# Row-maxima loads issued ahead of the next batch's rows, router pieces at the end of step 0, and another order in the last layer norm

## The chip, the core and the metric

The kernel runs on one core of one Trainium2 chip. The metric is the device time of one launch in microseconds (us). TensorE (PE) does the matrix products, VectorE (DVE), ScalarE (ACT) and GpSimd (Pool) the elementwise work, and SyncE (SP) issues most of the DMAs. Each engine takes its instructions strictly in the order in which the program writes them, and waits for the others on semaphores.

## What is computed

The reference, cut to what matters here (B = 8 batches, T = 512 tokens, D = 256, H = 16 heads):

```python
qkv = x @ qkv_w.T + qkv_b
attn = softmax(where(causal, -inf, q k^T * scale)) ; seq_out = attn @ v
# a causal memory per head, read by line coordinates, gives `gated`
y = (seq_out + gated * (x @ memv_w.T + memv_b)) @ out_w.T + out_b
x1 = layernorm(x + y)
top2, gates = top_k(x1 @ wr + br, 2), softmax over the two    # 4 experts
f = sum over the two of gate * (expert(x1) - c_expert + sum of all c)
out = layernorm(x1 + f)
```

## The kernel before

**The pipeline over batches.** Step i works on three batches at once: it projects the queries and keys of batch i+1 and finds the row maxima of batch i's scores, does scores, exponentials, values and memory of batch i-1, and the output projection, layer norm, routing and scatter of batch i-2. The order of the pieces within a step is a table, `stages_of_a_step()`; each engine runs its own share of it (`run`). Steps 0 and 1 are written out, 2 to 5 are a loop of two, 6 to 8 are written out again (`schedule`). After them comes the feed-forward part over tiles of routed rows (557 to 944 us), and last the second layer norm.

**Row maxima.** The softmax subtracts each row's maximum inside the score product itself: the negated maxima stand as one extra row of the query tile (`q_st`, printed as arena_a). The path is: PE forms 20 pieces of scores for half the heads (L1449), DVE takes each piece's maxima (L2090), PE transposes them (L1464), ACT writes them to `max_row` (L1190), and SP moves that row with two DMAs into the query tile (L693, `max_rows_in`). The scores of that half (L1409) wait for these DMAs. Half 0 of batch i is found in step i and its scores are the first thing PE does in step i+1; half 1 is begun as `ahead_maxima` at the end of step i and finished in step i+1.

**Rows of the next batch.** Queries and keys of batch i+1 go to DRAM in another layout (L681, `rows_to_dram`, 8 DMAs), and from there into the tiles that the maxima and scores read (L604 to L608, `rows_from_dram`, 10 DMAs for each half). Half 0's loads wait until the rows are out and until score piece 19 of the step has read the old contents, half 1's wait for piece 39, the last of the step. The normalised rows of batch i-2 go to `sums` (L668, `store`), which waits for ACT's last block of them (L1121). All of these come from SP's one stream.

**Step 0.** It has no scores yet: queries, 20 + 3 maxima pieces, and three `router` pieces (PE L1517; L1523; L1528 and L1530) that fold the output projection into the router's weights, each followed by a few small operations of DVE (L1747 to L1751; L1754; L1756, L1757 and the splits after them). Step 1 begins with 64 products (L1553) for the experts' output at zero, and then score piece 0.

**The last layer norm.** 32 blocks of 128 rows and 3 kept ones, in groups (`GROUPS`): blocks 8 to 15, 16 to 23, 0 to 7, 24 to 31, kept. For groups 0, 1, 3 and 4 DVE takes statistics (L2334, L2342), for group 2 ACT sums and squares (L1265, L1274). ACT's `seed` (L1281, L1283) and DVE's `deviations` (L2358 to L2367) give the scale; then ACT (L1289), Pool (L1049) and DVE (L2373) scale the blocks that `SCALED_BY` gives to 'a', 'p' and 'd', four blocks to a unit. SP stores the units in the order `UNITS_STORED` (L822), and when all have landed Pool scatters the three kept blocks (L1055).

The order of SP before, in a step from 1 on:

```python
if t:
    b = i - 2
    store(b, par)
...
if ab and before_end(i, 1):
    rows_to_dram(i + 1)
    ...
    rows_from_dram(i + 1, 1 - par, 0)
...
if ab:
    if later(i, 1):
        max_rows_in(i, par, 0)
    if before_end(i, 1):
        rows_from_dram(i + 1, 1 - par, 1)
```

Of the kernel before, what the change touches and what calls it, by code (L numbers as in the profile page):

```python
# [51 lines left out]
GROUPS = [(8, 16), (16, 24), (0, 8), (24, BLOCKS), (BLOCKS, BLOCKS + KEPT_BLOCKS)]  # L52
SUMMED_BY_ACT, KEPT_GROUP = 2, 4
UNIT = 4
UNITS_STORED = (2, 3, 4, 0, 5, 1, 6, 7)
SCALED_BY = {0: "aaaa", 1: "aaaa", 2: "pppp", 3: "pppp", 4: "ppdp", 5: "ppdp", 6: "aapd", 7: "aapd", 8: "dada"}
CHUNK = 1024
CHUNKS = 4

# [119 lines left out]
def attention_and_ffn(nc, x_tok, x_tr, w_proj, qk_bias, v_bias, mem_bias, gate_bias, mem_scale, iter_mix, decay_logits, w_out,  # L179
                      w_out_by_out, out_bias, out_bias_cols, w_route, b_route, w_1, b_1, w_2, b_2, out):  # L180
    ctx = ExitStack()
    with ctx:
# [298 lines left out]
        block = ctx.enter_context(nc.Block())  # L481

        stages = stages_of_a_step()
        first_stages = [s for s in stages if s[0] == "queries"] + [s for s in stages if s[0] != "queries"]
        tail_stages = stages_of_the_tail()

        def run(mine, i, ab, c, t):
# [46 lines left out]
        def blocks_for(engine, g):  # L534

            return [n for n in range(*GROUPS[g]) if SCALED_BY[n // UNIT][n % UNIT] == engine[0]]

# [57 lines left out]
        def before_end(i, n):  # L595

            return not isinstance(i, int) or i + n < B
# [13 lines left out]
        def _(sp):  # L611
# [53 lines left out]
            def store(b, par):  # L665

                sp.wait_ge(x1_done, n_of(4 * b + 4))
                sp.dma_start(sums[bass.ds(value(b * T), T), :].rearrange("(c p) d -> p c d", p=P), res_of[par][:, :, 0:D]).then_inc(x1_out_s, 16)  # L668
# [20 lines left out]
            def max_rows_in(b, par, half_no):  # L689

                sp.wait_ge(mrow_done, n_of(2 * b + half_no + 1))
                for p in range(2):
                    sp.dma_start(q_st[par][64 * p + 48:64 * p + 49, JH * half_no:JH * half_no + JH, :].rearrange("o j (c t) -> o (j c) t", t=P),  # L693
                                 max_row[:, half_no, p, :]).then_inc(mrow_in, 16)

            def rows_from_dram(a, par, m):

                if later(a, 2):
                    sp.wait_ge(st_ready, n_of(40 * (a - 2) + 20 * m + 20))
                if m == 0:  # L700
                    for n in range(4):
                        sp.wait_ge(rows_out[n], n_of(32 * a + 32))
                n_of.stand(a)
                for p in range(2):
                    rows_of_heads(sp, par, m, p)
# [9 lines left out]
            def step(i, par, ab, c, t):  # L715
                if isinstance(i, int) and i == B:
                    sp.wait_ge(order_done, 1)
                    for p in range(E):
                        expert_at.append(sp.value_load(order_i[0:1, p:p + 1], min_val=0, max_val=E - 1))
                    sp.wait_ge(st_ready, 40 * (B - 1))  # L720
                    for m in (0, 1):
                        load_weights(m)
                if ab:
                    if before_end(i, 2):
                        sp.wait_ge(xlo_done, n_of(i + 2))
                        n_of.stand(i)
                        load_x(value(i + 2))
                if c:
                    max_rows_in(i - 1, 1 - par, 1)
                if t:  # L730
                    b = i - 2
                    store(b, par)
                if ab and not later(i, 1):
                    router_weights_in()
                    decays_out()
                    max_rows_in(i, par, 0)
                    decays_in()
                if ab and before_end(i, 1):
                    rows_to_dram(i + 1)
                    if not later(i, 1):  # L740
                        const_row_of_keys(1)
                    rows_from_dram(i + 1, 1 - par, 0)
                if isinstance(i, int) and i == B:
                    sp.wait_ge(z_done, 4 * (B - 1))
                    load_weights(2 * E - 1)
                    sp.wait_ge(ln_ready, 4 * B)
                    sp.wait_ge(xlo_done, B)
                    for m in range(4):
                        sp.wait_ge(rows_out[m], 32 * B)
                    sp.wait_ge(c_out, 16 * E)  # L750
                    sp.dma_start(b2_all, bass.AP(tensor=b_2.tensor, offset=0, ap=[[0, P], [D, E], [1, D]])).then_inc(base_in, 16)
                    sp.dma_start(base, bass.AP(tensor=c_rows.tensor, offset=0, ap=[[0, P], [D, E], [1, D]])).then_inc(base_in, 16)
                    sp.wait_ge(scattered, 128 * (B - 2))
                    sp.wait_ge(fill_out, 16 * (E + 1))
                    sp.wait_ge(table_done, 3)
                    load_rows(0, 0)
                    load_rows(1, 1)
                    sp.wait_ge(cs_ready, 6 * B)
                    for m in (5, 6):
                        load_weights(m)  # L760
                if ab:
                    if later(i, 1):
                        max_rows_in(i, par, 0)
                    if before_end(i, 1):
                        rows_from_dram(i + 1, 1 - par, 1)
                    if not later(i, 1):
                        constants_out()
# [291 lines left out]
        def _(act):  # L1059
# [200 lines left out]
            def sums_of(g):  # L1260

                first, end = GROUPS[g]
                for n in range(first, end):
                    act.wait_ge(fin_in[home_of(n)], 16)
                    act.activation(fin(n), fin(n), ACT.Identity, accum_out=sum_f[:, 0, n:n + 1]).then_inc(square_done, 1)  # L1265
                act.wait_ge(square_done, end - first)
                act.activation(sum_f[:, 0, first:end], sum_f[:, 0, first:end], ACT.Copy, scale=-1.0 / D).then_inc(square_done, 1)
# [8 lines left out]
            def seed(g):  # L1276

                first, end = GROUPS[g]
                at = g + 1
                act.wait_ge(fin_var, at)  # L1280
                act.activation(rs_f[:, 2, first:end], rs_f[:, 0, first:end], ACT.Ln).then_inc(fin_seed, 1)  # L1281
                act.wait_ge(fin_seed, 2 * at - 1)
                act.activation(rs_f[:, 1, first:end], rs_f[:, 2, first:end], ACT.Exp, scale=-0.5).then_inc(fin_seed, 1)  # L1283
# [5 lines left out]
                    act.activation(fin(n), fin(n), ACT.Identity, bias=shift_f[:, n:n + 1], scale=rs_f[:, 1, n:n + 1]).then_inc(scaled_act, 1)  # L1289

            act.preload_act_table_set("natural_log_exp_and_others")
            sums_of(SUMMED_BY_ACT)
            seed(0)
            squares_of(SUMMED_BY_ACT)
            seed(1)
            seed(2)
            scaled(2)
            seed(3)
# [371 lines left out]
        def _(dve):  # L1670
# [705 lines left out]
            bias_for(0, 0)  # L2376
            ffn_schedule(dve, tile, lambda: dve.wait_ge(table_done, 9))
            deviations(0)
            statistics(16, 24)
            aggregates(1)  # L2380
            statistics(24, 28)
            squares_in(2)
            deviations(1)
            deviations(2)
            scaled(1)
            statistics(28, 32)
            aggregates(3)
            kept_rows()
            statistics(BLOCKS, BLOCKS + KEPT_BLOCKS)
# [51 lines left out]
```

## Time and profile before

| what | value |
|---|---|
| median of 3 runs | 991.99 us (992.4, 991.99, 986.04) |
| profiled execution, its own time | 986.83 us |
| its span, first to last instruction | 984.6 us |
| mean granted TensorE clock | 0.956 |
| busy share: PE, DVE, ACT, Pool | 91%, 74%, 60%, 43% |

The profiled execution is one launch, 2.2 us longer than its span and 5.16 us below the median. The granted clock is 1.00 at 2.4 GHz and 0.50 at 1.2 GHz; a value between means that the stretch holds some of both. Everything below is read from that one execution.

### The profile page before, as it was taken

Reading aid. Unit: us, or ns where it says so; the run is one execution under the profiler, and the core shown is the slowest. Engines: PE = TensorE matmul, PEld = TensorE weight load, DVE = VectorE, ACT = ScalarE, POOL = GpSimd, SP = SyncE. Lnnn points to the kernel's source line nnn. Section 1 sums busy time; section 2 is a strip of 40 time slices with the busy share of each in tenths; the row PEclk is TensorE's granted clock in tenths of the full one; section 3 lists DMA queues with packets and bytes.
Section 4 is the critical chain, followed back from the end, with each engine's and each line's share of the span. In section 5 each row is a group of like instructions: output and inputs, shape, how many; then the busy total and the mean of one; then the engine's idle time right before and its main releaser. Section 6 shows DMA issues by size and latency. Waiting matters only on the chain. (4 is left out here: it accounts for less than half of the span.)

```text
span 984.6 us, 26319 instructions
## 1 busy us (share of the span) xinstructions
PE 892.8 (91%) x7836; PEld 662.7 (67%) x7837; DVE 731.3 (74%) x2701; ACT 588.9 (60%) x1357; POOL 427.0 (43%) x413
## 2 busy tenths in 40 slices
PE   4899999898998999999999599999999999999960
PEld 1355756556666566575666388798889789988850
DVE  5657899796897997989998787675657755555564
ACT  4157465563564655746557588766687566666663
POOL 7338066363553654645546414332322522322333
PEclk9699999998999999999999799999999999999985
DMA  6766104306025041050224442232323333332365
GB/s 190 244 200 190 34 24 134 84 22 177 24 72 125 23 150 47 27 170 1 71 105 149 151 120 45 48 52 45 49 45 66 85 53 55 48 50 44 45 203 177
DMA packets 60502, 89.72 MB, mean 91 GB/s; under 512 B 8797, under 2 KB 49905, under 8 KB 59345
## 3 DMA queue, kind: packets, MB, share of 16 engines
q1 hardware_dynamic: 44772, 60.74, 20.8%
q0 software_dynamic: 13728, 21.90, 11.6%
q10 hardware_dynamic: 1876, 5.51, 1.7%
q8 instruction: 66, 1.08, 0.5%
q14 instruction: 60, 0.48, 0.2%
HBM read 52.53 MB, written 35.47 MB: 89 GB/s over the span
## 5 line engine op out<-in xcount | busy, mean ns | idle before, releaser
L1168 ACT ACTIVATE arena_b<-st 128x512 f32<-128x512 f32 x320 | 180.8, 596 | 93.1 <-PE st L1411 91.2
L2090 DVE CUSTOM_DVE_ANT_0 junk<-sm,mask_ts 128x512 bf16<-128x512 f32 (+3 forms) x512 | 221.4, 484 | 16.2 <-PE sm L1449 14.9
L1010 POOL DMA_INDIRECT sums<-arena_b x64 | 111.8, 1747 | 259.0 <-DVE arena_b L2314 249.0
L2276 DVE TENSOR_TENSOR arena_b<-arena_b 128x256 f16<-128x256 f32 (+1 forms) x280 | 111.7, 411 | 92.7 <-ACT arena_b L1250 89.5
L1409 PE MATMUL st<-arena_a 128*128 128x384 f16 (+3 forms) x512 | 127.9, 303 | 17.4 <-DMA arena_a<-max_row 14.3
L1612 PE MATMUL st<-arena_b,arena_a 128*128 128x256 f16 (+1 forms) x840 | 112.0, 270 | 13.9 <-DVE arena_b L1970 12.2
L1449 PE MATMUL sm<-arena_a 128*128 128x512 f16 (+3 forms) x512 | 117.0, 310 | 1.7 <-DVE maxes L2090 1.0
L1612 PE MATMUL sm<-arena_b,arena_a 128*128 128x256 f16 (+1 forms) x840 | 112.0, 270 | 0.0
L1625 PE MATMUL pv<-arena_a,arena_b 128*128 x816 | 111.6, 273 | 0.0
L1625 PE MATMUL sm<-arena_a,arena_b 128*128 x792 | 108.8, 273 | 0.0
L1246 ACT ACTIVATE arena_b<-sm,arena_b 128x256 f32<-128x256 f32 (+1 forms) x140 | 65.5, 468 | 63.1 <-PE sm L1612 48.6
L1246 ACT ACTIVATE arena_b<-st,arena_b 128x256 f32<-128x256 f32 (+1 forms) x140 | 65.3, 467 | 63.3 <-PE st L1612 53.7
L1612 PEld LDWEIGHTS st<-arena_b,arena_a 128*128 x840 | 79.7, 98 | 25.2 <-issue 15.4
L1411 PE MATMUL st<-mask_st,ident_b 128*128 128x128 bf16 x512 | 95.1, 220 | 0.0
L1409 PEld LDWEIGHTS st<-arena_a 128*128 128x128 f16 x512 | 51.0, 100 | 60.6 <-issue 21.0
L907 POOL DMA_INDIRECT slots<-res,slot_i x64 | 64.0, 1001 | 54.9 <-DVE slot_i L2079 37.5
L1612 PEld LDWEIGHTS sm<-arena_b,arena_a 128*128 x840 | 80.9, 99 | 10.2 <-issue 0.2
L1625 PEld LDWEIGHTS pv<-arena_a,arena_b 128*128 128x128 f16 x816 | 79.1, 98 | 9.5
L1625 PEld LDWEIGHTS sm<-arena_a,arena_b 128*128 128x128 f16 x792 | 76.6, 98 | 9.1
L1429 PE MATMUL pv<-arena_b 128*32 128x512 f32 (+3 forms) x1024 | 80.5, 438 | 0.0
L1358 PE MATMUL ms<-arena_b 128*128 128x212 f16 (+2 forms) x576 | 74.6, 279 | 0.0
L1449 PEld LDWEIGHTS sm<-arena_a 128*128 128x128 f16 x512 | 42.6, 100 | 34.8 <-DVE maxes L2090 18.9
(386 smaller groups left out, 1708.5 us busy)
## 6 DMA issues: line engine op xcount, KB each, us to landing
arena_b<-slots SPq DMA_DIRECT2D x32, 260.0 KB, 2.7
arena_a<-w SPq DMA_DIRECT2D x8, 1024.0 KB, 7.2
arena_b<-x_tr SPq DMA_DIRECT2D x8, 512.0 KB, 3.9
q_rows<-arena_b SPq DMA_DIRECT2D x32, 128.0 KB
k_rows<-arena_b SPq DMA_DIRECT2D x32, 128.0 KB
res<-x_tok POOLq DMA_DIRECT2D x8, 512.0 KB, 6.0
sums<-res SPq DMA_DIRECT2D x8, 512.0 KB, 3.4
arena_a<-q_rows SPq DMA_DIRECT2D x30, 128.0 KB
```

The costliest lines, as they stand in the source:

```text
L1010: pool.indirect_dma_start(sums, bass.IndirectOffsetOnAxis(ap=token_now[:, 1 - par, m:m + 1], axis=0), y_out[1 - par][:, m, :], None, compu ...
L1168: act.activation(probs[:, q, :], st_ps[piece % 2][:, :], ACT.Exp, scale=SCORE_SCALE).then_inc(exp_done, 1)
L1246: act.activation(g_32[:, hc % 4, 0:rows], u_bank(hc)[:, 0:rows], ACT.Gelu, bias=b1_now[:, par, hc:hc + 1], scale=1.0 / W_SCALE).then_inc(g ...
L1358: last = pe.matmul(out, xs[b_par][:, kc, shift:shift + P], ws[:, kc, cols:cols + n_cols], start=start and kc == 0 and n == 0, stop=stop an ...
L1409: pe.matmul(out[:, at:at + width], ks[:, h % 2, h // 2, s * P:(s + 1) * P], qs[:, h // 2, s * P:T], start=m == 0, stop=False, skip_group_c ...
L1411: last = pe.matmul(out[:, at:at + P], ident_b[:, :], mask_st[:, :], start=False, stop=True, skip_group_check=True)
L1429: last = pe.matmul(out[32 * hl:32 * hl + 32, s * P:T], v_aug[:, s, 4 * g + hl, :], probs[:, slot, col:col + width], start=cls == 0, stop=c ...
L1449: last = pe.matmul(sm_ps[n % 3][:, at:at + width], qs[:, j, tile * P:(tile + 1) * P], ks[:, p, j, 0:width], start=m == 0, stop=True, skip_ ...
L1612: last = pe.matmul(u_bank(hc)[:, 0:rows_in_tile(t)], w_by_expert[:, up_expert, at:at + P], xs[par][:, kc, 0:rows_in_tile(t)], start=kc == ...
L1625: last = pe.matmul(y_ps[1 - par][:, m * D:(m + 1) * D], gs[1 - par][:, hc, m * P:(m + 1) * P], w_by_expert[:, down_expert, at + lo * CHUNK ...
L2090: last = dve.tensor_tensor_reduce(junk[:, n % 3, at:at + width], sm_ps[n % 3][:, at:at + width], mask_ts[:, T - width:T], 1.0, NEG, ALU.ad ...
L2276: dve.tensor_tensor(g_lo[par][:, hc, 0:rows], g_32[:, hc % 4, 0:rows], g_hi[par][:, hc, 0:rows], ALU.subtract).then_inc(hid_done, 1)
```

## The change

Three edits, no arithmetic changed.

1. **SP's order.** From step 1 on, the two DMAs of half 0's maxima come before the ten loads of the next batch's half 0, not after them; and the store of batch i-2 comes after the eight DMAs that take the next batch's rows out, not before them.
2. **Step 0.** The three router pieces come last in the step on PE and DVE.
3. **Last layer norm.** ACT does group 0's seed and its blocks before group 2's sums, and group 1's seed before group 2's squares; DVE takes a share of group 0, and does group 1's deviations and blocks in the midst of group 3's statistics; the blocks are given out anew, and the fifth and fourth units of the store order change places.

```diff
-UNITS_STORED = (2, 3, 4, 0, 5, 1, 6, 7)
-SCALED_BY = {0: "aaaa", 1: "aaaa", 2: "pppp", 3: "pppp", 4: "ppdp", 5: "ppdp", 6: "aapd", 7: "aapd", 8: "dada"}
+UNITS_STORED = (2, 3, 4, 5, 0, 1, 6, 7)
+SCALED_BY = {0: "apap", 1: "apap", 2: "apda", 3: "dpap", 4: "pdpd", 5: "pdpd", 6: "aapd", 7: "aapd", 8: "dada"}
...
-        first_stages = [s for s in stages if s[0] == "queries"] + [s for s in stages if s[0] != "queries"]
+        first_stages = [s for s in stages if s[0] == "queries"] + [s for s in stages if s[0] not in ("queries", "router")] + [("router", n) for n in range(3)]
...
                 if c:
                     max_rows_in(i - 1, 1 - par, 1)
-                if t:
-                    b = i - 2
-                    store(b, par)
...
                     if not later(i, 1):
                         const_row_of_keys(1)
-                    rows_from_dram(i + 1, 1 - par, 0)
+                        rows_from_dram(i + 1, 1 - par, 0)
+                if t:
+                    b = i - 2
+                    store(b, par)
...
                     if later(i, 1):
                         max_rows_in(i, par, 0)
+                        if before_end(i, 1):
+                            rows_from_dram(i + 1, 1 - par, 0)
                     if before_end(i, 1):
                         rows_from_dram(i + 1, 1 - par, 1)
...
+            seed(0)
+            scaled(0)
             sums_of(SUMMED_BY_ACT)
-            seed(0)
+            seed(1)
             squares_of(SUMMED_BY_ACT)
-            seed(1)
             seed(2)
...
             deviations(0)
+            scaled(0)
             statistics(16, 24)
             aggregates(1)
-            statistics(24, 28)
+            statistics(24, 26)
+            deviations(1)
+            scaled(1)
+            statistics(26, 28)
             squares_in(2)
-            deviations(1)
+            statistics(28, 30)
             deviations(2)
-            scaled(1)
-            statistics(28, 32)
+            statistics(30, 32)
             aggregates(3)
```

SP's stream in step 1, the first step in which its order changes, the change against the kernel before (`q_rows` and `k_rows` are the next batch's rows, `max_row` the maxima):

```order
 L681 DMA k_rows<-arena_b 8x16x512 x4
-L604 DMA arena_a<-q_rows 32x2048
-L605 DMA arena_a<-q_rows 16x2048
...
-L608 DMA arena_a<-k_rows 32x2048
-L693 DMA arena_a<-max_row 1x16x128 x2
+L693 DMA arena_a<-max_row 1x16x128 x2
+L604 DMA arena_a<-q_rows 32x2048
+L605 DMA arena_a<-q_rows 16x2048
...
+L608 DMA arena_a<-k_rows 32x2048
```

The pair of maxima DMAs has moved ahead of the whole block of ten row loads; the same holds in steps 2 to 6.

The stream of PE in step 0 before, from the first maxima to the second router piece (`st<-w_r` are the router's products, `sm<-arena_a` maxima pieces):

```order
L1449 MATMUL sm<-arena_a 128x512 x2
L1517 MATMUL st<-w_r,one_of_d 128x4 x2
L1449 MATMUL sm<-arena_a 128x384
L1449 MATMUL sm<-arena_a 128x128
...
L1458 MATMUL st<-ident,o_t 128x16
L1523 MATMUL st<-w_r,t 128x4 x4
L1449 MATMUL sm<-arena_a 128x256 x2
```

And the same engine now, at the end of step 0 (three lines of code were added above, so L1449 is L1452 here, L1464 is L1467, L1517 is L1520, L1553 is L1556):

```order
L1452 MATMUL sm<-arena_a 128x256 x2
L1467 MATMUL sm<-ident,maxes 16x128 x2
L1452 MATMUL sm<-arena_a 128x512 x2
L1452 MATMUL sm<-arena_a 128x384
L1452 MATMUL sm<-arena_a 128x128
L1520 MATMUL st<-w_r,one_of_d 128x4 x2
L1526 MATMUL st<-w_r,t 128x4 x4
L1531 MATMUL st<-w_r,out_b_cols 128x4
L1533 MATMUL st<-w_o,v_b 128x4
...
L1556 MATMUL pv<-outer,gb 32x256
```

All maxima pieces, the transposes and the three pieces ahead now stand before the first router product, and the router's three products stand one behind the other just before L1553 (now L1556).

ACT's stream in the last layer norm before (`o_t` holds blocks 0 to 7, `outer` blocks 8 to 19):

```order
L1291 ACT_TABLE_LOAD
L1265 ACTIVATE o_t,arena_b<-o_t 128x256 x8
L1267 ACTIVATE arena_b<-arena_b 128x8
L1281 ACTIVATE arena_b<-arena_b 128x8
L1283 ACTIVATE arena_b<-arena_b 128x8
L1274 ACTIVATE pts,arena_b<-o_t,arena_b 128x256 x4
```

And ACT's now (L1265 is L1267 here, L1281 and L1283 are L1283 and L1285, L1289 is L1291):

```order
L1293 ACT_TABLE_LOAD
L1283 ACTIVATE arena_b<-arena_b 128x8
L1285 ACTIVATE arena_b<-arena_b 128x8
L1291 ACTIVATE outer<-outer,arena_b 128x256 x3
L1267 ACTIVATE o_t,arena_b<-o_t 128x256 x8
L1269 ACTIVATE arena_b<-arena_b 128x8
L1283 ACTIVATE arena_b<-arena_b 128x8
L1285 ACTIVATE arena_b<-arena_b 128x8
L1276 ACTIVATE pts,arena_b<-o_t,arena_b 128x256 x4
```

A seed and three scaled blocks of group 0 now stand ahead of the sums, and group 1's seed between the sums and the squares.

## Rows read from the trace of the kernel before

**Rows 1.** Waits of PE: engine, line, waited for; total us, times, longest.

```profile
PE st L1409 <- DMA arena_a<-max_row: 14.3, 6, 3.5
```

**Rows 2.** Timeline of PE: start us, us, instruction, [idle before <- releaser].

```profile
432.87 0.39 PE L1409 MATMUL st<-arena_a 128*128 128x512 f16 x1 [0.90 <-DMA arena_a<-max_row]
...
491.51 0.39 PE L1409 MATMUL st<-arena_a 128*128 128x512 f16 x1
```

**Rows 3.** Windows: stretch, us, busy (count) of PE, PEld, DVE, ACT, POOL; clock, DMA, GB/s.

```profile
111.62:172.18 60.56, 60.22 (x541) 39.40 (x537) 55.32 (x219) 36.19 (x83) 29.62 (x27) 1.00 0.24 73
175.44:235.98 60.54, 60.20 (x537) 39.41 (x537) 52.78 (x211) 35.70 (x82) 33.12 (x32) 1.00 0.29 83
239.48:302.36 62.88, 62.82 (x537) 40.68 (x537) 52.71 (x211) 35.71 (x82) 33.10 (x32) 0.95 0.25 75
305.46:367.19 61.73, 61.67 (x537) 40.36 (x537) 52.75 (x211) 35.70 (x82) 32.31 (x31) 0.97 0.30 82
370.44:431.97 61.53, 61.52 (x537) 40.37 (x537) 52.78 (x211) 35.68 (x82) 33.09 (x32) 0.97 0.24 75
```

**Rows 4.** Timelines of DVE, ACT, SP and PE around the end of step 2.

```profile
145.84 1.40 DVE L1728 SCALAR_TENSOR_TENSOR arena_b<-ms,qk_b,arena_b 128x512 f16<-128x512 f32 x2
...
155.34 0.43 SPq L668 DMA_DIRECT2D sums<-res  x1
...
166.56 0.34 SPq L604 DMA_DIRECT2D arena_a<-q_rows  x1
...
166.73 0.36 ACT L1190 ACTIVATE max_row<-sm 16x256 f16<-16x256 f32 x1
...
170.70 2.05 SPq L693 DMA_DIRECT2D arena_a<-max_row  x2
...
202.63 0.38 PE L1449 MATMUL sm<-arena_a 128*128 128x512 f16 x1
```

**Rows 5.** Timelines of ACT and SP near the end of step 7.

```profile
486.12 0.36 ACT L1190 ACTIVATE max_row<-sm 16x256 f16<-16x256 f32 x1
...
486.50 1.15 SPq L693 DMA_DIRECT2D arena_a<-max_row  x2
```

**Rows 6.** The maxima DMAs by their line, L693, all 32 of them.

```profile
DMA to landing us min/median/max: 1.6/1.9/4.4
```

**Rows 7.** Windows in steps 0 and 1, columns as in group 3.

```profile
21.60:26.80 5.20, 5.19 (x12) 1.58 (x12) 3.34 (x11) 0.69 (x1) 4.55 (x15) 0.50 0.92 230
26.80:33.63 6.83, 3.42 (x16) 1.23 (x15) 3.63 (x8) 2.06 (x3) 6.29 (x26) 1.00 1.02 275
33.63:49.44 15.81, 15.28 (x57) 7.70 (x57) 12.69 (x64) 0.36 (x3) 0.00 (x0) 0.50 0.61 225
49.44:56.22 6.78, 6.78 (x72) 3.01 (x71) 3.12 (x15) 0.37 (x1) 0.00 (x0) 0.66 0.48 116
```

**Rows 8.** Timelines of PE and DVE in step 0.

```profile
33.63 0.99 PE L1517 MATMUL st<-w_r,one_of_d 128*128 128x4 f32 x4 [3.27 <-POOL token L894]
...
34.66 0.16 DVE L1747 TENSOR_TENSOR w_r<-w_r,st 128x8 f32<-128x8 f32 x1 [2.01 <-PE st L1517]
...
38.29 0.17 DVE L1754 COPY w_o<-st 128x8 f32<-128x8 f32 x1 [1.69 <-PE st L1523]
...
49.30 0.08 DVE L2090 DVE_READ_ACCUMULATOR2_ANT maxes<- 128x1 f32 x1
...
51.24 0.64 PE L1553 MATMUL pv<-outer,gb 128*32 128x256 f32 x1
```

**Rows 9.** Timelines of ACT, DVE and SP in the last layer norm.

```profile
951.37 0.42 ACT L1265 ACTIVATE o_t<-o_t 128x256 f32<-128x256 f32 x1 [6.97 <-DMA o_t<-sums]
...
955.29 0.17 DVE L2358 TENSOR_TENSOR arena_b<-arena_b 128x8 f32<-128x8 f32 x1 [1.93 <-ACT arena_b L1283]
...
962.47 4.04 ACT L1289 ACTIVATE o_t<-o_t,arena_b 128x256 f32<-128x256 f32 x8 [1.13 <-DVE arena_b L2365]
...
970.22 0.37 SPq L822 DMA_DIRECT2D out<-mv_odd  x1
```

## The prediction

> **What bounds the kernel now.** I read the windows by step first. Between its first and last products a step of the loop keeps PE busy for 60.20 of 60.54 us, with DVE at 52.8, ACT at 35.7 and Pool at 33 [rows 3]. Inside a step PE is therefore the bound, and whatever another engine gains there is worth nothing. The time that can be won lies between the steps. The list of PE's waits says where: the score products L1409 waited 14.3 us in six places for the DMAs of the row maxima [rows 1]. Set the ends of the windows against the next starts: 172.18 to 175.44, 235.98 to 239.48, 302.36 to 305.46, 367.19 to 370.44 [rows 3], and 431.97 to 432.87 [rows 2, 3]. These are 3.26, 3.50, 3.10, 3.25 and 0.90, together 14.0 us, all at the ends of steps 2 to 6; the other 0.3 is a sixth wait elsewhere, which the change leaves. At the end of step 7 the same product starts without a wait [rows 2].
>
> The same windows show a second price. The two steps with the clock at 1.00 took 60.56 and 60.54 us; the three with it at 0.95 to 0.97 took 62.88, 61.73 and 61.53 with the same 537 or so products [rows 3]. A wait of some 3 us was followed by a stretch at 1.2 GHz three times in four, and that cost 2.34, 1.19 and 0.99 us, together 4.5.
>
> **Part 1: SP's order.** What ends the wait is read from the timelines at the end of step 2 [rows 4]. ACT has written the maxima at 166.73 + 0.36 = 167.09. SP began the ten row loads at 166.56, half a us before, and issues nothing else until they are through: the maxima go out at 170.70, for 2.05 us. PE would have wanted them at 172.18 [rows 3]. Where no row loads stand ahead, at the end of step 7, ACT ends at 486.48 and SP issues at 486.50, for 1.15 us [rows 5]; PE does not wait there [rows 2]. A maxima DMA lands 1.6 to 4.4 us after issue, 1.9 in the middle [rows 6].
>
> After the change the two DMAs go at 167.1, end their issue at 168.3 and land at about 170.2 in the middle case. PE wants them at 172.18, so 2 us are spare and the wait goes whole: five times, -14.0 us. With the slowest landing, 4.4, it is 172.7, half a us late at each of five ends: -11.5. What is late next at that point? Nothing that PE needs: the score product has its queries and keys from the step before.
>
> What pays for it: the ten row loads, moved behind two issues, start at some 168.3 instead of 166.56 and end by 172.4. Half 1's loads wait for the step's last scores in any case. The first maxima of the next batch use half 0 at about 202.6 [rows 4], 30 us later, so the delay of 2 us is covered. If that cover were gone, every us late would cost PE one us a step. The store, moved behind the eight DMAs that take the rows out, costs nothing: it left at 155.34 because it waits for ACT's last normalised block, while the last queries and keys were done by DVE at 147.2 [rows 4]. The eight DMAs, queued behind the store until now, can go some 8 us earlier, and have that time before the store's own wait ends. By that too the row loads would have been clear of the maxima; either edit of SP alone would do most of this part.
>
> The clock: with no wait ahead of L1409 I take all 4.5 us as won, since the step from 111.62, which began without a wait for the maxima (none of the six in [rows 1] lies there), was at 1.00 throughout [rows 3]. The lower bound of this gain is zero, if the 1.2 GHz stretches have another cause; the step from 175.44 had its wait and yet no fall, so a wait is not enough by itself. Part 1: -18.5 us, which is all that these rows hold; -11.5 at the other end.
>
> **Part 2: step 0.** Before, PE stands for 3.27 us at the first router product, waiting for Pool's constants, and DVE for 2.01 and 1.69 us on the products of the router [rows 8]. The clock, which had risen at about 26.8 after 5.2 us of dense products, is at 0.50 in the whole stretch 33.63 to 49.44 [rows 7]. The maxima pieces go at DVE's pace and the last ends at 49.38 [rows 8]. Without the two waits, and without some 0.9 us of DVE's small router steps and of a piece that PE gave late behind them, they end 4.6 us earlier, at 44.8. Then follow, one behind the other, PE's transposes and the three pieces ahead (1.4 us at 1.2 GHz), the first router product with DVE's steps behind it (1.0 + 0.6), the second (1.9 + 0.2), the third (1.7): 44.8 + 6.8 = 51.6, against 51.24 before for the start of L1553 [rows 8]. So the maxima win 4.6 us and the router's chain, no longer spread among them, gives it back. All then hangs on the clock. If it stays low, as it was, L1553 starts 0.4 us later and step 1 begins some 0.5 us later than at 56.22; if it rises only 4.6 us after L1553 starts, it is 1.1 us later (before, a mean of 0.66 over the 6.78 us from 49.44 is 4.6 us at 0.50 and 2.2 at 1.00 [rows 7]). If the clock, high at 30 us, never falls, the router's chain is 2 us shorter and L1553's 64 products take 3.4 us instead of the 5.0 up to 56.22 that they took partly at 1.2 GHz: step 1 begins at 53.3, -2.9 us.
>
> I take +0.5. In the stretch at 0.50 PE's rows fill 15.28 of 15.81 us at 1.2 GHz [rows 7] and the clock did not come back; the same pieces, fed at DVE's pace, fill about half of that time at 2.4 GHz, and no row here shows the clock held over so little. Against it: the low stretches that I see begin at a wait of some 3 us of PE, and the change takes away the one at 33.63.
>
> The Trainium skill, "TensorE: Matmul & The Clock Gate", bears on this from two sides. Its section "Part 1: The HAM clock gate" has the gate throttle again after the array has stood idle, by which the clock would stay up here and the sum be 966.6; "A second HAM failure mode: psum-queue depth-cycling" describes a kernel whose short idle gaps between groups of products were enough to make the clock swing, which is what DVE's pace would do to PE here, and gives 970.0. The trace has falls behind long waits and no stretch like this one, so it shows neither.
>
> **Part 3: the last norm.** Group 0's statistics are ready when ACT begins the sums at 951.37, but its seed stands behind them, so DVE gets it only at 955.29 [rows 9]. With the seed first, DVE does without its wait of 1.93 us, begins at 953.4, and after four small operations of 0.2 us group 0 is ready at about 954.2. But then ACT does three blocks of group 0 (0.5 us each, by the 4.04 us for 8 [rows 9]) before the sums: these start near 955.8, 4.4 us later than at 951.37, and group 2's chain moves with them. ACT gets back four of the eight blocks of group 2 (2.0 us) and the seed. Followed through DVE, group 3's deviations come at 969.4 instead of 968.1 and the last store, issued at 970.22 [rows 9], at 971.4: +1.2. The end of the kernel hangs on that store, since the scatter of the kept blocks waits for all of them. Bounds: +2.2 if ACT's turn is longer by one wait, -0.6 if the last store, with less traffic ahead, lands quicker by what the others show. Pool and DVE, now with a share of group 0, are off this path.
>
> **Sum.** The profiled execution: 986.83 - 14.0 - 4.5 + 0.5 + 1.2 = 970.0 us. The median of the runs before is 5.16 above it, with one run of three below it. Which runs are longer I can't see; the varying piece that the trace does show is the fall of the clock behind the waits (1.0 to 2.3 us for each, present at three of five), and this goes with the waits. So I take 970 for the median too.
>
> **Rivals.**
> (a) The clock stays up in step 0: -2.9 instead of +0.5, 966.6. For it: the low stretch in step 0 and the three in the loop each begin at a wait of 3 us, and none such is left between 21.6 and 51. Against it: the half-empty PE.
> (b) The 5.2 us between the median and the profiled execution have another cause and stay, or the stretches at 1.2 GHz come back behind some other gap (4.5): 975. For it: the wait before 175.44 had no fall, so waits do not explain the clock alone.
> (c) Another wait takes the place of the one removed: the maxima land at the slow end because the eight row DMAs and the 512 KB store are now nearer ahead of them in the same queue. At 4.4 us, half a us is lost at each end; if the clock also falls there, 970 + 2.5 + 4.5 = 977; with 1.5 us lost, 982. Against it: the rows out from 147 and the store at 155 are long landed by 167.
> (d) Slower than before: half 0's loads, now last of three in SP's stream, come so late that PE waits for them at the first maxima of the next batch. The place is the piece at 202.6; the price is 1 us per us, at five steps. To pass 992 each must wait 4.4 us, that is the loads land 30 + 4 us later than I reckon. It would need SP held at a wait for the maxima, with PE in turn waiting for the rows. Nothing in the rows points to it.
> That the edit does nothing can't be: the order of SP's stream is fixed by it.
>
> **How the numbers follow.** Chances: my forecast (970) 0.43; (a) 0.33; (b) 0.14; (c) 0.07; (d) 0.03. The range runs from 963 ((a) with the last norm at its lower bound is 964.8, and a fall of the clock that is not in the profile, won too, some 2 more) to 978 ((b), and the mild form of (c)). One per cent of 991.99, 9.9 us, is about what a measurement of this kernel tells from no change: within 982.1 to 1001.9 lie the hard end of (c) and the near end of (d). Faster 0.93, same 0.05, slower 0.02.
>
> **What would show it.** In the trace after: no wait of L1409 at the ends of steps 2 to 6, SP issuing the maxima within 0.1 us of ACT's end, and steps of 60.5 us at clock 1.00; the first score product of step 1 at 56.7 (or 53.3 under (a)) with the clock between 31 and 50 us telling which; the last store issued 20.0 us after the load that ACT's sums wait for has landed (before, 970.22 - 951.37 = 18.85). I'd be wrong if PE waits for rows or for maxima at the step ends, or if the clock falls in the steps without a wait.

## The result and the profile after

The changed kernel takes 979.53 us in the median of 4 runs (976.08 to 981.03), the kernel before 992.18 us (986.04 to 992.4): a ratio of 0.9882 with a 95% interval of 0.9835 to 0.9929, that is 12.7 us less where 22 were forecast. The profiled execution took 976.08 us, its span is 974.1 us, 10.5 below the 984.6 of before.

The list of PE's waits in the changed kernel (engine, line, waited for; total us, times, longest us; L1409 is L1412 now) answers to [rows 1]:

```profile
PE st L1615 <- DVE arena_b L1973: 12.3, 2, 11.7
...
PE st L1412 <- issue: 4.5, 1, 4.5
...
PE ms L1361 <- ACT pts L1160: 2.3, 2, 1.9
```

No product waits for the maxima any more. But two rows are new: one of 4.5 us at the same line L1412, put down to nothing that the profile shows ("issue"), and one of 2.3 us for ACT. The timeline of several engines, at the ends of steps 2 and 3 and at the beginning of step 6 (to set beside [rows 2, 4]), shows where they are:

```profile
167.00 0.36 ACT L1192 ACTIVATE max_row<-sm 16x256 f16<-16x256 f32 x1
167.38 1.22 SPq L693 DMA_DIRECT2D arena_a<-max_row  x2
172.39 0.39 PE L1412 MATMUL st<-arena_a 128*128 128x512 f16 x1
...
237.43 0.61 PE L1412 MATMUL st<-arena_a 128*128 128x512 f16 x1 [4.48 <-issue]
...
363.01 0.80 POOL L899 DMA_DIRECT2D res<-x_tok  x1 [3.85 <-DMA slots<-res,slot_i]
371.40 0.20 ACT L1157 ACTIVATE sg<-ms 128x16 f32<-128x16 f32 x1 [2.83 <-DMA res<-x_tok]
371.98 1.43 PE L1361 MATMUL ms<-arena_b 128*128 128x64 f16 x12 [1.94 <-ACT pts L1160]
```

At the end of step 2 all goes as forecast: SP issues the maxima 0.02 us after ACT's end, and PE starts step 3 without a wait. At the end of step 3, where the loop of two steps jumps back to its head, PE stands longer than before, 4.48 us against 3.50 (235.98 to 239.48 in [rows 3]); the maxima had been issued at 227.88. And in step 6 ACT waits 2.83 us for the tokens that Pool loads (`res<-x_tok`), and PE then 1.94 us for ACT. The windows of steps 2 to 6, columns as in [rows 3], from first product to first product:

```profile
111.89:172.39 60.50, 60.15 (x542) 39.40 (x538) 55.26 (x219) 36.17 (x83) 29.61 (x27) 1.00 0.26 76
172.39:232.95 60.56, 60.22 (x541) 39.41 (x537) 55.71 (x219) 36.16 (x83) 33.15 (x32) 1.00 0.33 90
237.43:299.89 62.46, 62.41 (x537) 40.34 (x538) 52.60 (x211) 35.67 (x82) 32.30 (x31) 0.96 0.26 73
299.89:360.38 60.49, 60.15 (x541) 39.42 (x538) 55.51 (x219) 36.17 (x83) 33.09 (x32) 1.00 0.34 89
360.38:424.39 64.01, 61.77 (x541) 40.52 (x538) 55.55 (x219) 36.01 (x83) 33.16 (x32) 0.97 0.30 79
```

Three of the five steps have the 60.5 us that was forecast for all. The other two lose, beside their waits of 4.48 and 1.94 us, 2.0 and 1.6 us to a clock at 0.96 and 0.97: 10.0 us in all. From ACT's maxima of step 1 to those of step 7 the profiled runs differ by 379.89 - 371.71 = 8.2 us, where 18.5 were forecast. The rest of the 10.5 lies mainly behind: from ACT's maxima of step 7 to PE's last wait for work, a stretch that holds the feed-forward part and that no edit touches, the changed kernel's profile takes 464.1 us and that of before 466.9. It differs by some us from run to run, and this 464.1 is the shortest of all fourteen profiles here (the others 465.6 to 470.9, 468.1 in the middle).

Step 0 in the changed kernel, in windows from the first maxima piece to the start of step 1 [rows 7]:

```profile
29.34:34.35 5.01, 2.88 (x18) 1.26 (x16) 4.46 (x19) 1.05 (x4) 2.46 (x23) 0.99 1.03 361
34.35:44.22 9.87, 7.91 (x23) 1.60 (x23) 9.81 (x48) 0.00 (x0) 0.00 (x0) 0.50 0.87 318
44.22:51.33 7.11, 6.29 (x26) 5.20 (x27) 2.58 (x12) 0.37 (x1) 0.00 (x0) 0.50 0.51 118
51.33:56.58 5.25, 5.25 (x65) 2.43 (x65) 1.12 (x7) 0.00 (x0) 0.00 (x0) 0.67 0.92 309
```

The maxima end at 44.2, the 64 products start at 51.33 and step 1 at 56.58 (forecast 44.8, 51.6, 56.7), with the clock at 1.2 GHz from 34.3 us on, until 54.7. Last, ACT and SP in the last norm (L1289 is L1291, L1265 is L1267) [rows 9]:

```profile
943.36 1.58 ACT L1291 ACTIVATE outer<-outer,arena_b 128x256 f32<-128x256 f32 x3 [1.71 <-DVE arena_b L2370]
944.85 0.40 ACT L1267 ACTIVATE o_t<-o_t 128x256 f32<-128x256 f32 x1
...
960.64 0.37 SPq L824 DMA_DIRECT2D out<-mv_odd  x1
```

From the end of PE's last wait for work (953.41 before, 942.69 now) to the last store's issue it is 16.8 us before and 17.95 now, the forecast's 1.1 us more; but the last store lands after 3.21 instead of 3.84 us, the scatter follows, and from that same point to the end of the span it is 31.2 us before and 31.4 now. The sign that was named for this part came out: 20.0 us from the landing of the load that ACT's sums wait for (940.64) to that store's issue.

### The profile page after: what moved, and what is told of

The parts are those of the page before. It is cut to its first block and busy times, and to the rows that moved or that the text cites. A ratio compares the mean times of both kernels' runs of the same rounds, so it can differ in the third digit from the quotient of the medians.

```text
span 974.1 us, 26323 instructions
## 1 busy us (share of the span) xinstructions
PE 888.2 (91%) x7836; PEld 660.1 (68%) x7837; DVE 733.4 (75%) x2705; ACT 587.0 (60%) x1356; POOL 422.6 (43%) x410
## 5 line engine op out<-in xcount | busy, mean ns | idle before, releaser
L1012 POOL DMA_INDIRECT sums<-arena_b x64 | 108.6, 1696 | 259.5 <-DVE arena_b L2317 249.5
L1412 PE MATMUL st<-arena_a 128*128 128x384 f16 (+3 forms) x512 | 127.2, 302 | 7.6 <-issue 4.5
L1452 PE MATMUL sm<-arena_a 128*128 128x512 f16 (+3 forms) x512 | 117.0, 309 | 4.0 <-DVE maxes L2093 3.1
L1412 PEld LDWEIGHTS st<-arena_a 128*128 128x128 f16 x512 | 50.9, 99 | 50.0 <-issue 16.4
L1452 PEld LDWEIGHTS sm<-arena_a 128*128 128x128 f16 x512 | 42.2, 99 | 37.6 <-DVE maxes L2093 21.8
```

Source lines behind the costliest of these rows:

```text
L1012: pool.indirect_dma_start(sums, bass.IndirectOffsetOnAxis(ap=token_now[:, 1 - par, m:m + 1], axis=0), y_out[1 - par][:, m, :], None, compu ...
L1412: pe.matmul(out[:, at:at + width], ks[:, h % 2, h // 2, s * P:(s + 1) * P], qs[:, h // 2, s * P:T], start=m == 0, stop=False, skip_group_c ...
L1452: last = pe.matmul(sm_ps[n % 3][:, at:at + width], qs[:, j, tile * P:(tile + 1) * P], ks[:, p, j, 0:width], start=m == 0, stop=True, skip_ ...
```

## The experiments

Theory 1: SP's order took away the maxima wait, and what is missing was taken by two waits that had lain under it: PE's jump to the head of the loop, and the token load, to which PE now comes some 3 us earlier and which has half 0's row loads beside it. Rivals: the other two edits lost it; or rows and maxima still wait for each other in a way that the records do not name. All twelve runs, each in 6 timed runs (8 for the written-out kernel before), in three sets with a kernel before of their own (e1 to e4, e5 to e8, e9 to e12; medians compare directly within a set):

| run | median us | kernel before | ratio, 95% interval |
|---|---|---|---|
| e1 SP's two edits | 976.56 | 990.31 | 0.9853 (0.9819 to 0.9888) |
| e2 store edit alone | 974.89 | 990.31 | 0.9837 (0.9801 to 0.9873) |
| e3 maxima edit alone | 976.62 | 990.31 | 0.9866 (0.9831 to 0.9902) |
| e4 whole change, loop written out | 976.48 | 990.31 | 0.9862 (0.9825 to 0.99) |
| e5 SP's edits and router | 978.11 | 989.01 | 0.9897 (0.9854 to 0.994) |
| e6 SP's edits and last norm | 975.16 | 989.01 | 0.9888 (0.9845 to 0.993) |
| e7 store edit, loop written out | 966.5 | 989.01 | 0.9783 (0.9745 to 0.982) |
| e8 kernel before, loop written out | 976.02 | 989.01 | 0.9889 (0.9853 to 0.9925) |
| e9 store edit, half 1 loaded later | 973.15 | 989.22 | 0.9842 (0.9803 to 0.988) |
| e10 whole change again | 979.78 | 989.22 | 0.989 (0.9851 to 0.993) |
| e11 e7 and router | 969.07 | 989.22 | 0.979 (0.9755 to 0.9826) |
| e12 e7 and last norm | 966.29 | 989.22 | 0.9772 (0.9735 to 0.981) |

**SP's edits, together and alone (e1 to e3).** e1 is the change without the router and norm edits. e2 has only

```diff
-                if t:
-                    b = i - 2
-                    store(b, par)
...
                     rows_from_dram(i + 1, 1 - par, 0)
+                if t:
+                    b = i - 2
+                    store(b, par)
```

and e3 only

```diff
-                    rows_from_dram(i + 1, 1 - par, 0)
+                        rows_from_dram(i + 1, 1 - par, 0)
...
                         max_rows_in(i, par, 0)
+                        if before_end(i, 1):
+                            rows_from_dram(i + 1, 1 - par, 0)
```

> Only SP's two edits; step 0 and the last norm as before. Theory 1 (all of the gain comes from SP's order, and what is missing of it was taken by two other waits at the step ends, PE's return to the head of the loop and the load of the next tokens): 979 us, the same as the whole change within 2 us, with a wait of 4 to 5 us at the end of step 3 that is not for the maxima. Rival (SP's order gives the 18.5 us that was forecast, and the other two edits lose 6 of them): 973 to 974 us.

> Only the store behind the eight DMAs that take the rows out; the row loads of half 0 still stand ahead of the maxima, but can go some 12 us earlier. Theory 1: no wait for maxima at any step end, and since half 0's loads have left the step ends, the wait at the head of the loop is shorter than 4.5 us and the wait for the token load goes: 974 to 977 us. Rival (the return to the loop's head costs its 4.5 us whatever else moves): as both of SP's edits, 979. Rival (the maxima must stand first): waits of 3 us come back, 990.

> Only the maxima ahead of half 0's row loads; the store stays ahead of the rows. Theory 1: the maxima wait goes as in the whole change, half 0's loads lie at the step ends, 979 to 981 us with the wait at the head of the loop. Rival (rows that leave late hold up the maxima or PE): above 984.

Each removes the maxima waits at the step ends, and each gives 13 to 16 us: 976.56, 974.89, 976.62. The edits do the same thing twice, as the prediction had it; they don't add. Of the times expected only e2's held. e1 came out 3 us below the whole change, between theory and rival, and e3 2.4 us below the lower end of its own. The wait at the head of the loop is there in all three, 4.96, 3.48 and 4.36 us. Step 6 of e1 also waits 1.24 us for the tokens; in e2, where half 0's row loads can go more than 10 us before the step's end, no such wait of over 0.6 us is left.

e1 and e2 differ by one thing, the place of half 0's loads in SP's stream: at the step ends in e1 (from 167.14 us on in step 2), well before them in e2 (from 150.31 on). So this pair shows what these loads do to Pool's token load. From step 3 on (171 to 480 us), who waited for it (total us, times) and its landing, in e1:

```profile
  ACT sg L1157: 5.4, 4
DMA to landing us min/median/max: 4.5/7.0/8.0
```

and in e2, where nothing but Pool itself waited for it:

```profile
DMA to landing us min/median/max: 4.4/4.6/5.4
```

**The loop written out (e4, e8, e7).** The edit, on the whole change, on the kernel before, and on e2:

```diff
-            with eng.Fori(0, (B - 4) // 2) as k:
-                step(Count(k, 2, 2), 0, True, True, True)
-                step(Count(k, 2, 3), 1, True, True, True)
+            for n in range(2, B - 2):
+                step(n, n % 2, True, True, True)
```

> The whole change, with steps 2 to 5 written out in place of the loop of two. Theory 1 (the 4.48 us at the end of step 3 are PE's jump back): that wait falls under 0.5 us, the clock does not fall behind it, and the time is 6 us less, 973 to 974. Rival (PE waits there for data, maxima or rows, and the record does not name them): the wait stays at 3 us or more, 979.

> The kernel before with steps 2 to 5 written out and nothing else. Theory (at the end of step 3 two waits lay side by side, maxima and jump, and either alone is over 3 us): the maxima wait of 3 us stays at all of the ends of steps 2 to 5, and the time is within 2 us of the kernel before. Rival (the wait before the head of the loop was the jump alone): that one wait goes, with its fall of the clock, and the time is 5 to 6 us less.

> The store behind the rows, nothing else of the change, and steps 2 to 5 written out. Theory (the two waits left at the step ends are the jump back to the loop's head and the token load beside half 0's row loads, and neither is left here): no wait of PE over 1 us between the start of step 1 and step 7, steps of 60.5 us, the time 971 us, the best of all. Rival (written-out code has its own waits for instructions): 975 us.

In e4 no PE wait is left at any step end: the 4.48 us were the jump, not data. Its time is still 2.5 us above its forecast; its half 0 loads lie at the step ends, and in four steps ACT waits 1.06 to 2.63 us for the tokens. The two longest waits of PE in e4 that follow from it:

```profile
186.24 0.90 PE L1360 MATMUL ms<-arena_b 128*128 128x64 f16 x12 [1.73 <-ACT pts L1159]
...
369.60 0.90 PE L1360 MATMUL ms<-arena_b 128*128 128x64 f16 x12 [1.47 <-ACT pts L1159]
```

e8 was the surprise: neither forecast holds. The kernel before, with its order untouched, gains 13 us from writing out the loop alone. Its PE, ACT and SP rows (L1409, L1190, L604 and L693 are L1408, L1189, L603 and L692):

```profile
162.89 0.32 SPq L603 DMA_DIRECT2D arena_a<-q_rows  x1
...
164.76 0.36 ACT L1189 ACTIVATE max_row<-sm 16x256 f16<-16x256 f32 x1
...
166.91 1.21 SPq L692 DMA_DIRECT2D arena_a<-max_row  x2
171.51 0.39 PE L1408 MATMUL st<-arena_a 128*128 128x512 f16 x1 [1.29 <-DMA arena_a<-max_row]
...
233.74 0.39 PE L1408 MATMUL st<-arena_a 128*128 128x512 f16 x1 [1.90 <-DMA arena_a<-max_row]
295.88 0.39 PE L1408 MATMUL st<-arena_a 128*128 128x512 f16 x1 [1.81 <-DMA arena_a<-max_row]
357.80 0.39 PE L1408 MATMUL st<-arena_a 128*128 128x512 f16 x1 [1.58 <-DMA arena_a<-max_row]
```

The maxima waits are still there, but 1.3 to 1.9 us instead of 3.1 to 3.5. SP begins half 0's loads 1.87 us before ACT's maxima here, 0.17 us before in [rows 4]: it has the rows out sooner (store and eight DMAs in 5.9 us, from 153.21 to 159.10, against 6.8 from 155.34 on before). In the loop of before ten register instructions stand among these nine DMAs (L166, L169), written out there is none. The kernel before shows the same within itself: in its step 6, which stands outside the loop, the nine take 5.95 us, and the maxima wait at that end is the short one, 0.90 us [rows 2]. These 0.9 us are a part of the 1.3 to 2.0 us by which the waits at the ends of steps 2, 4 and 5 shrank; what the rest is stays open. And behind the shorter waits the clock did not fall once. In the profiles the waits are 7.0 us less, the falls 4.5, and that is nearly all of the 12.6 us from the maxima of step 1 to those of step 7.

e7 has neither the jump nor half 0's loads beside the tokens, and is, with e12, the best kernel of all: 966.5 us. Its windows from ACT's maxima of one step to those of the next, from step 1 on:

```profile
106.18:166.45 60.27, 59.97 (x539) 39.48 (x538) 55.36 (x219) 36.11 (x84) 26.66 (x24) 1.00 0.24 72
166.45:226.72 60.27, 59.97 (x539) 39.48 (x538) 55.42 (x219) 36.12 (x84) 33.06 (x32) 1.00 0.29 89
...
347.25:407.52 60.27, 59.97 (x539) 39.48 (x538) 55.51 (x219) 36.11 (x84) 33.06 (x32) 1.00 0.28 81
```

Each of the five, the two left out too, takes 60.26 or 60.27 us at clock 1.00. From ACT's maxima of step 1 to those of step 7 this is 359.98 us, 19.9 less than in the kernel before: the 18.5 us of the prediction's Part 1 were there to be won, once the jump was gone too. The kernel is 22.5 us faster than the one before in its set (966.5 against 989.01) and 4.5 below its own forecast of 971; that this is as much as the prediction gave to the whole change is chance, since the router and norm edits are not in it.

**What the jump costs (e9).** In e2's kernel, half 1's row loads wait for one score piece more, so that no row load is in flight when PE jumps:

```diff
-                    sp.wait_ge(st_ready, n_of(40 * (a - 2) + 20 * m + 20))
+                    sp.wait_ge(st_ready, n_of(40 * (a - 2) + 21 * m + 20))
```

> The store behind the rows, as in the run with that edit alone, the loop kept, and half 1's row loads wait for the first score piece of the next step, one piece later than before, so that no row load is in flight while PE jumps back. Theory (the jump waits for instructions that come by DMA, and row loads beside them make it longer): the wait at the loop's head is 2.5 us or less, with no fall of the clock behind it, against 3.48 with half 1's loads and 4.0 to 5.0 with both halves' beside it. Rival (the jump costs its 3.5 us by itself): 3.4 to 3.6. The time 971 us by the first, 974 to 975 by the second.

The rival holds for the wait, 3.48 us as in e2; the time, 973.15, lies between the two forecasts. The windows of PE's wait at the head of the loop, in e9:

```profile
232.34:235.82 3.48, 0.00 (x1) 0.01 (x1) 2.67 (x8) 0.60 (x1) 0.80 (x1) 0.80 0.03 5
```

in e2:

```profile
231.74:235.22 3.48, 0.01 (x1) 0.00 (x1) 2.68 (x8) 0.60 (x1) 0.00 (x0) 1.00 0.63 196
```

and in the changed kernel:

```profile
232.95:237.43 4.48, 0.00 (x1) 0.01 (x1) 2.67 (x8) 0.60 (x1) 0.80 (x1) 0.80 0.90 198
```

The last figure but one is the DMA engines' busy share: 0.03 in e9, 0.63 in e2, and the wait is 3.48 us in both. So 3.48 us is the price of the jump by itself, and no row load beside it is needed for that.

The profiles also have the jump itself, an instruction of PE's sequencer (PEldq) on the loop's line. Its durations, in ns (min/median/max), and the first and last start, in the kernel before:

```profile
L505 PEldq COMPARE_BRANCH  x2: 83/2338/4594, 234.6 to 365.8; - x2
```

in the changed kernel:

```profile
L505 PEldq COMPARE_BRANCH  x2: 83/2828/5574, 231.6 to 359.1; - x2
```

The first of the two goes back to the loop's head, the second leaves the loop and takes 0.08 us. In the kernel before PE works off what it was given earlier until 235.98, 1.4 us into the jump, and then stands. The jump lasted until 239.2, and the maxima had landed at 239.1 (issued at 234.69, landed 4.4 us later). So the 3.50 us at this place [rows 3] were this jump and the maxima wait side by side, and the jump ended last: with the maxima early, the 3.50 us would have stood.

Where half 0's loads lie at the step end too it was 3.92 to 4.96 in six runs (e1, e3, e5, e6, e10 and the first of the whole change, with 0.57 to 0.90 of the DMA engines' time); since the longest is not the one with the busiest engines, what adds that half to one and a half us stays open.

**The router and the norm (e5, e6, e10 to e12).**

```diff
-        first_stages = [s for s in stages if s[0] == "queries"] + [s for s in stages if s[0] != "queries"]
+        first_stages = [s for s in stages if s[0] == "queries"] + [s for s in stages if s[0] not in ("queries", "router")] + [("router", n) for n in range(3)]
```

is put on e1 (e5) and on e7 (e11); the norm's edit on the same two (e6, e12).

> SP's two edits and the router pieces last in step 0; the last norm as before. Theory (the router's chain, all at the end of the step, costs 2 to 5 us, since the clock falls in DVE's maxima stretch all the same): step 1 begins 2 to 5 us later, counted from the start of step 0's projection, than in the run with SP's edits alone, and the time is 979 to 981 against 976.6 there. Rival (as forecast, plus half a us): 977 us. Rival (the clock stays up): 973 us.

> SP's two edits and the new order of the last norm; step 0 as before. Theory (what group 0 wins, ACT's later sums give back): from the end of the feed-forward part to the end of the span within 0.4 us of 31.2, the time 976.6 as with SP's edits alone. Rival (the forecast's plus 1.2): 977.8 and 32.3 us for the tail.

> The whole change once more, beside the other three on one chip: 978 to 980 us, with the wait at the head of the loop at 4 to 5 us.

> The store behind the rows and the loop written out, with the router pieces last in step 0. Against the same kernel without the router edit (966.5 us). Theory (the router's chain in a row costs 2 to 4 us, the clock low through it): 969 to 970 us and step 1 begins 36 to 39 us after the start of step 0's projection, against 34.5. Rival (half a us, as forecast): 967.

> The store behind the rows and the loop written out, with the new order of the last norm. Against the same kernel without it (966.5 us). Theory (nothing won, nothing lost): 966 to 967 us. Rival (1.2 us longer, as forecast): 967.7.

On e1 the two edits can't be told from nothing by time (978.11 and 975.16, with ranges of 7 us each, and e1 is in another set). In the profiles step 1 begins 36.5 us after the projection in e5 against 33.3 in e1, as expected, and e6's tail is 31.1 us, as expected. The changed kernel again, e10, took 979.78 us, as expected, with 3.92 us at the loop's head, just under the 4 expected. The times of e11 and e12 are as their theories had them. On e7, whose runs lie closer, the router edit costs 969.07 - 966.29 = 2.8 us against e12 of the same set (2.5 between the means, with a 95% interval of some 0.1 to 4.9, so its size is loose), and the norm's edit nothing that can be seen (966.29 against 966.5 in the set before). e10 and e12 happen to start step 0's projection (PE's first product of the queries and keys, at 21.61 in the kernel before) within 0.06 us of each other, at 20.99 and 20.93, and so are a pair to read side by side. PE in e10, with the router last:

```profile
44.46 0.59 PE L1467 MATMUL sm<-ident,maxes 128*16 128x128 f32 x2 [1.46 <-DVE maxes L2093]
...
51.57 0.64 PE L1556 MATMUL pv<-outer,gb 128*32 128x256 f32 x1
...
57.46 0.39 PE L1412 MATMUL st<-arena_a 128*128 128x512 f16 x1
```

PE in e12, with the router among the maxima:

```profile
33.23 0.61 PE L1517 MATMUL st<-w_r,one_of_d 128*128 128x4 f32 x4 [2.76 <-DMA out_b_cols<-out_bias_cols]
...
47.03 0.59 PE L1464 MATMUL sm<-ident,maxes 128*16 128x128 f32 x2
...
48.83 0.64 PE L1553 MATMUL pv<-outer,gb 128*32 128x256 f32 x1
...
54.36 0.39 PE L1409 MATMUL st<-arena_a 128*128 128x512 f16 x1
```

The edit brings the transposes 2.6 us earlier, and then 7.1 us of router chain pass to the 64 products instead of 1.8: step 1 begins 3.1 us later.

## Why the prediction was wrong, step by step

**The step that failed is in Part 1: "the wait goes whole: five times, -14.0 us", with the sentence "What is late next at that point? Nothing that PE needs".** At four of the five ends the wait did go whole. At the end of step 3 a second wait lay under it, PE's own jump to the head of the loop. The list of waits gave the whole 3.50 us to the maxima, as it names one releaser only, and I took it so. Two signs were at hand: the loop stands in the code of the kernel before, and its profile has the jump itself, 4.59 us long. What was late next was PE's own return to the head of the loop. Of the 18.5 us, this kept 4.48 of wait and 2.0 of clock. That it is 1.0 us more than the 3.50 of before is the part that stays open above.

The Trainium skill states this mechanism, in "Runtime: NRT & Kernel Launch", section "Instruction fetch mechanics": a taken branch whose target lies outside the engine's small window of instructions makes it stop until they have been fetched by DMA. The runs here agree, with 3.48 us for PE and a loop body of some 2,160 products and weight loads (541 and 538 a step), and no such wait once the steps are written out; that the time goes into fetching is the page's account, the runs show the jump and its price.

**The second miss in Part 1 is "the ten row loads ... so the delay of 2 us is covered".** It was covered for those who read the rows. But Pool's token load, which starts when the scatters have landed, had been sheltered by the maxima wait: PE comes to its use some 3 us earlier now. And the loads that were moved lie beside it: from step 3 on its landing takes 6.6 us in the middle (8.3 at most) in the changed kernel, 5.9 (6.7) before, 4.9 (5.7) in e7. In step 6 ACT was late by 2.83 and PE by 1.94 us, and the clock took 1.6 us more. Which steps it strikes changes from run to run (step 6 in the first profile, steps 3 and 6 in e10, none in e6). That it is the loads beside it that decide is shown by e1 against e2, which differ in nothing else: without the maxima wait in both, ACT is late by 0.62 to 2.13 us in four steps of e1 and in none of e2. e7 and e12 have no such wait from step 2 on either.

**The clock.** The step "with no wait ahead of L1409 I take all 4.5 us as won" failed with the one before it: two waits were left, two falls came with them, and 3.6 us came back. The reading under it held: in no run did one of these steps have a fall without a wait. As the prediction said, a wait is not enough by itself: e10's 3.92 us at the loop's head had no fall, and a wait for tokens of 1.94 us (the changed kernel) or 2.19 us (e10) had one, while e8's four of 1.3 to 1.9 us had none.

**Part 2** had the order of events right, and the clock did stay at 1.2 GHz through DVE's pace: rival (a) is out, and the fall at 34.3 us came without the wait of 3 us that it was built on (the last waits of PE ahead of it are 1.93 and 1.52 us). In e10 it is so from 36 us on, with no gap of PE over 0.30 us between 34 and 43. (The sum for (a) is also 0.3 us off, 53.0 and not 53.3; nothing hangs on it.) That step 1 began at 56.58 where 56.7 was forecast is luck: the projection began 1.45 us earlier in this profile, at 20.16 and not at 21.61. Counted from it the price is 36.42 - 34.61 = 1.8 us and not 0.5. Of the terms, the maxima ended 0.9 us later than reckoned, the router's chain took 7.1 for 6.8 us and the products 5.25 for 5.1. And the one profile of before is the slowest of its order: in eight other runs of the old order step 1 begins 33.3 to 34.5 us after the projection, in five of the new one 36.4 to 39.3.

**Part 3** came out as forecast up to the last store's issue (+1.1 for +1.2), and its lower bound's reason, a quicker landing of that store, took 0.6 back; by time the edit can't be told from nothing (e12).

**Rivals.** (c), another wait in the place of the one removed, is what happened, at a chance of 0.07, though by neither of the ways that I gave. (d) did not occur: no PE wait for half 0's rows. (b) came true in its second half: stretches at 1.2 GHz came back behind other gaps, 3.6 us of the 4.5. Its first half is undecided. The median lies 3.45 us above the profiled execution, where the sum took 970 for both; but this profile had the shortest feed-forward stretch of all, and in e7 and e12, without such waits, the median lies 0.2 below and 0.5 above the profile. Of the 9.5 us by which the median missed, 6.1 lie in the profiled execution, where the short stretch hides some of the 10.0 us of waits and falls.

## What to carry to other kernels

A wait that is put down to one releaser may have a second under it; before taking the whole of it as won, look at what else happens at that point of the program, and a loop's jump back is one such thing. DMAs that are moved should be set against every transfer that is due in the time they move into, not only against their own readers. And the same edit can be had by more than one way: here the DMA order, the place of a store, and writing out the loop took 13 to 16 us each, and together they don't add: of the pairs, the store and the loop (e7) took 22, the two edits of SP 14 (e1).

## What the runs showed of the hardware

- A jump back over a loop body of some 2,160 PE instructions cost 3.48 us in two kernels, whether the DMA engines were at 0.03 or 0.63 of their time. With row loads of both halves beside it, it was 3.92 to 4.96 us in six. The loop of the feed-forward part, whose turns are shorter (21.8 us), shows no wait: in the changed kernel PE is busy throughout this window, which holds two of its jumps.

```profile
800.00:850.00 50.00, 50.00 (x461) 45.00 (x459) 29.14 (x95) 32.61 (x79) 14.34 (x10) 1.00 0.29 49
```

These jumps take 0.25 us at most (ns min/median/max, first and last start):

```profile
L523 PEldq COMPARE_BRANCH  x4: 76/215/247, 820.9 to 886.4; - x4
```

- SP's DMAs go out slower in this loop, where register instructions stand between them: a store and eight row DMAs take 6.7 to 7.0 us in the four looped steps of the kernel before, and 5.8 to 5.95 in its step 6 and in e8, where they are written out.
- The token load lands later with row loads beside it: 4.6 us after its issue, in the middle, in e2 and 7.0 in e1, where half 0's ten row loads had been moved next to it.
- Of PE's waits for maxima, tokens and the jump in steps 2 to 6 of all runs, nine of 1.2 to 1.9 us (four in e8) left the clock at 2.4 GHz; two, of 1.94 us (the changed kernel) and 2.19 us (e10), were followed by 1.2 GHz, and so were ten of the twelve of 3.1 to 5.0 us. And the clock fell with no such long wait where PE worked at DVE's pace: in the changed kernel PE was busy 2.88 of the 5.01 us up to 34.35, with one wait of 1.52 us, and then at 0.50 to 44.22 and beyond.
